# First attention: the score products move ahead of the transposes in three units of four

## The diff under test

In units whose number isn't a multiple of four, score(n+3) is issued before turn(n) instead of after it. In the units that are a multiple of four it stays behind turn(n), the turn of the inverses and the weighing.

```diff
                     for n in range(3):
                         score(n)
                     for n in range(UNITS):
+                        if n % QUAD and n + 3 < UNITS:
+                            score(n + 3)
                         turn(n)
                         if n % QUAD == 0 and n > 0:
                             turn_inverses(n // QUAD - 1)
                             weigh(n // QUAD - 1)
-                        if n + 3 < UNITS:
+                        if n % QUAD == 0 and n + 3 < UNITS:
                             score(n + 3)
                     turn_inverses(UNITS // QUAD - 1)
                     weigh(UNITS // QUAD - 1)
```

## What the kernel has to compute

```python
q = jnp.einsum('bsc,hcd->bhsd', xn, wq)
k = jnp.einsum('btc,hcd->bhtd', yn, wk)
v = jnp.einsum('btc,hcd->bhtd', yn, wv)
a = jax.nn.softmax(jnp.einsum('bhsd,bhtd->bhst', q, k) * D ** (-0.5), axis=-1)
if causal:
    s, t = (a.shape[-2], a.shape[-1])
    mask = (jnp.arange(t)[None, :] > jnp.arange(s)[:, None]).astype(a.dtype)
    a = a * mask
o = jnp.einsum('bhst,bhtd->bhsd', a, v)
```

## The kernel as it stood

| What | Value |
|---|---|
| time, median of 3 runs | 2074.62 us (2074.13 to 2076.19) |
| span of the profiled execution | 2082.0 us |
| first and last score product (L531) | 109.4 and 558.8 us from the start |
| TensorE busy, whole span | 1797.5 us (86%) |
| VectorE busy, whole span | 1276.7 us (61%) |
| ScalarE busy, whole span | 1038.0 us (50%) |
| 480 to 560 us: TensorE, VectorE, ScalarE busy of 80 us | 64.93, 70.88, 70.28 us |

### Its profile

How to read it: one execution, slowest core, us unless ns; L and a number is a source line. 1 busy time by engine, 2 the same in 40 slices (tenths; PEclk the granted TensorE clock), 3 DMA queues, 4 the chain that set the end, 5 groups by cost and what they waited for, 6 DMA issues and landing times. The chain is left out here.

```text
span 2082.0 us, 32325 instructions
## 1 busy us (share of the span) xinstructions
PE 1797.5 (86%) x11428; PEld 1190.9 (57%) x11428; DVE 1276.7 (61%) x2721; ACT 1038.0 (50%) x2198; POOL 698.8 (34%) x1001
## 2 busy tenths in 40 slices
PE   6988888888799897998899989999998998871895
PEld 3455555555566565766566655556666554550795
DVE  5478888898733485233788863258888344977112
ACT  3488888888722264121676741147675211540222
POOL 0022223232333343242465641125565112450322
PEclk9999999999999998999999999999999999995898
DMA  3441111110000100020000002010000000046595
GB/s 117 157 129 42 42 42 42 42 42 1 1 1 0 54 8 1 0 62 26 19 6 5 3 6 66 0 44 1 6 6 6 20 0 16 1 135 152 173 309 168
DMA packets 104896, 101.71 MB, mean 49 GB/s; under 512 B 34896, under 2 KB 88480, under 8 KB 104608
## 3 DMA queue, kind: packets, MB, share of 16 engines
q1 hardware_dynamic: 101664, 95.31, 15.4%
q0 software_dynamic: 3072, 4.34, 1.1%
HBM read 80.60 MB, written 16.92 MB: 47 GB/s over the span
## 5 line engine op out<-in xcount | busy, mean ns | idle before, releaser
L586 DVE TENSOR_REDUCE negmax<-sps 128x1 f32<-128x1024 f32 x256 | 308.3, 1215 | 36.4 <-PE sps L531 31.1
L630 ACT ACTIVATE prob<-sps,negmax 128x1024 f32<-128x1024 f32 x256 | 287.6, 1124 | 22.1 <-DVE negmax L586 18.3
L540 PE MATMUL sps<-ident,prob 128*128 128x128 f32 x1152 | 177.6, 282 | 57.6 <-ACT prob L630 56.6
L540 PEld LDWEIGHTS sps<-ident,prob 128*128 128x128 f32 x1152 | 134.0, 143 | 142.5 <-ACT prob L630 123.3
L1504 POOL TENSOR_TENSOR la_pr<-la_pr,la_ri 128x512 f32<-128x512 f32 x128 | 157.3, 1257 | 159.5 <-DVE la_ri L1567 159.5
L675 POOL TENSOR_TENSOR probT<-probT,after 128x128 f32<-128x128 f32 x256 | 117.0, 457 | 267.8 <-DVE probT L594 192.2
L1754 ACT ACTIVATE la_pr<-la_pr,la_nx 128x256 f32<-128x256 f32 x256 | 126.4, 494 | 127.4 <-DVE la_nx L1608 127.4
L531 PE MATMUL sps<-ks,qs 128*128 128x512 f16 x512 | 162.6, 393 | 10.6 <-DVE ores L606 4.4
L1939 PE MATMUL la_bs<-lf_zT,lfw 128*128 128x512 f32 x352 | 153.0, 594 | 0.0
L1514 POOL TENSOR_TENSOR la_qs<-la_qn,ores 128x256 f32<-128x256 f32 x128 | 113.9, 921 | 89.3 <-DVE la_qn L1621 89.3
L639 ACT COPY probT<-sps 128x512 f32<-128x512 f32 (+1 forms) x192 | 101.9, 531 | 40.4 <-PE sps L540 40.4
(11 more groups left out here) (375 smaller groups left out, 3742.3 us busy)
## 6 DMA issues: line engine op xcount, KB each, us to landing
w1e<-in_fc_T SPq DMA_DIRECT2D x16, 1024.0 KB, 5.7
w2e<-in_fc_T SPq DMA_DIRECT2D x16, 1024.0 KB, 8.9
qs<-q_parts SPq DMA_DIRECT2D x128, 64.0 KB, 1.9
ks<-k_parts SPq DMA_DIRECT2D x128, 64.0 KB, 1.9
q_parts<-parts SPq DMA_DIRECT2D x8, 512.0 KB, 3.6
k_parts<-parts SPq DMA_DIRECT2D x8, 512.0 KB, 3.6
lfw<-in_L_ffn_w SPq DMA_DIRECT2D x6, 640.0 KB
ores<-in_L_ffn_wqkv SPq DMA_DIRECT2D x2, 1536.0 KB, 6.5
```

Source lines behind the costliest of these rows:

```text
L540: mm = pe.transpose(slots[n % 4][:, at * P:(at + 1) * P], prob[:, n % 3, t * P:(t + 1) * P], ident[:])
L586: dve.tensor_reduce(negmax[:, n % 4:n % 4 + 1], slots[n % 4][:], X, ALU.max, negate=True).then_inc(s.max_done, 1)
L630: act.activation(prob[:, n % 3, :], slots[n % 4][:], ACT.Exp, bias=negmax[:, n % 4:n % 4 + 1], accum_out=rowsum[:, tile % 2, n % QUAD:n % ...
```

## On the chip

Change in run time: +1.3%.

The kernel after takes 2106.43 us (median of 4 runs, 2098.62 to 2108.1) against 2075.4 us for the kernel before in the same comparison: ratio 1.0126, 95% interval 1.0086 to 1.0166, so slower by 1.3%. The execution profiled after has a span of 2104.8 us.

What follows compares the result with a forecast made beforehand. The first attention was taken as paced by ScalarE and VectorE, TensorE having slack. Added chain time of 5 us a quad, 40 us over eight quads, all on the path, gave 2113 us, between 2086 and 2136, slower (chance 0.91).

Steps and rivals of the forecast that it cites:

- The link of the ring: First attention, seven-block tile: evacuation, score, turn and hand-overs chain through three units of four, 2.1 us a link, 0.5 more.
- All of it on the path: First attention: the whole 40 us counts, since ScalarE and VectorE both then wait for turns; ScalarE already waits 40.0 us.
- The earlier scores bring little: First attention: a successor tile's fourth score comes a little earlier, but VectorE's 31.1 us wait is mostly for an unmoved score.
- The terms by length of tile: First attention: added us per tile, 1.3 with eight blocks, 1.1 with seven, falling to almost nothing with one; 5 a quad.
- The other side: First attention: chain hides behind exponentials and maxima, earlier scores take half of VectorE's 31.1 us, 2060 us; chance of faster 0.05.

## Review

### Why the prediction was right, and where its size was off

The prediction said: slower, by 38 us, to 2113 us, between 2086 and 2136. Measured were 2106.43 us against 2075.4 us, 31 us more.

**The main cause.** In three of four units the change puts a score product, which needs the copy out of the slot (evacuation) of the unit before, ahead of the transposes of another unit (its turn) on TensorE's in-order queue. Evacuation, score, turn and next evacuation become one ring, which advances one unit in 2.05 us in a tile of seven blocks, where it took 1.59 us before. The stage, from the first to the last score product, went from 449.4 to 479.7 us, 30.3 of the 31.0 us between the two medians. Neither ingredient does it alone: with only the wait for the evacuation ahead of the turn the stage was 2.5 us longer, with only a pair of products of the score's size ahead of the turn and no such wait 5.0 us; with both, and no score product moved at all, it was 34.6 us longer and the kernel took 2106.11 us. The stage can also be cut at the weighings, one stretch for each tile, and counted only where TensorE had its whole clock, which it lacked in parts of the stage before. So counted, the wait alone costs 0.85 us and the pair alone 1.30 us a quad of heads (eight tiles), both together 4.93 us and the change 4.40 us. The Trainium skill, "Trainium Architecture — The Big Picture", section "Inside one NeuronCore", says that each engine has its own instruction stream and that they meet only through semaphores. The trace agrees: a turn whose exponential had been read out at 424.53 us began at 427.25 us, 0.45 us behind a score that had waited for ScalarE until 426.80 us.

**The link of the ring.** Worked out as 0.58 for the evacuation, 0.45 for the score, 0.98 for the turn and about 0.1 for the hand-overs, 2.1 us for seven blocks; measured 2.05 us. Right.

**All of it on the path.** Right: a seven-block tile has two such links after the change, 0.46 us longer each, and took 0.93 us more. ScalarE's wait for turns rose from 40.0 to 77.2 us and VectorE's from 1.3 to 23.3 us, but such a rise is no proof by itself: with the score ahead in the first unit of three only ScalarE's rose to 63.2 us, and the stage was 5.0 us longer.

**The earlier scores bring little.** Right: VectorE's wait for scores was 31.1 us and is 36.5 us. ScalarE's wait for maxima, of which the prediction said nothing, fell by 9 us; that it gained time isn't shown, since ScalarE waits for turns instead.

**The terms by length of tile.** This is where the size was off: 5 us a quad were forecast and 3.73 us measured. About half of what is missing is the terms. At the whole clock the change costs 4.40 us a quad: 1.19, 0.93, 0.89 and 0.71 us with eight to five blocks, where 1.3, 1.1, 0.9 and 0.7 us were forecast, and 0.40, 0.10, 0.16 and 0.02 us with four to one, where it was 0.5, 0.3, 0.2 and nothing. With seven blocks the forecast counted two to three links of 0.5 us in a tile, and there are two of 0.46 us. With the change in the tiles of four blocks and fewer only, these cost 5.4 us over eight quads, not 8 us.

**The clock in the short tiles.** The other half, 0.67 us a quad, had no term: it is granted clock that the execution profiled before lost and the one after didn't. Windows of before, the first two around the start of a one-block tile, the third the whole stage:

```profile
385.00:388.00 3.00, 1.60 (x9) 0.54 (x7) 3.00 (x4) 2.33 (x6) 0.91 (x2) 1.00 0.00 0
390.00:392.00 2.00, 2.00 (x13) 0.89 (x6) 0.95 (x2) 1.06 (x3) 0.33 (x2) 0.50 0.00 0
109.00:559.00 450.00, 374.57 (x4020) 240.77 (x4021) 393.25 (x572) 389.15 (x762) 132.58 (x318) 0.97 0.16 44
```

and of after, inside a one-block tile and the whole stage (columns: window, us, busy time and instructions of TensorE's matmuls, its weight loads, VectorE, ScalarE and GpSimd, granted clock, DMA share, GB/s):

```profile
409.00:412.00 3.00, 1.50 (x8) 0.54 (x6) 3.00 (x4) 2.34 (x6) 0.92 (x2) 1.00 0.38 109
109.00:589.00 480.00, 368.44 (x4021) 239.16 (x4021) 401.70 (x572) 392.96 (x762) 133.96 (x318) 1.00 0.15 41
```

Between 390 and 392 us the mean granted clock of before was 0.50, the lower of the two levels (1.2 of 2.4 GHz), and a pair of score products there took 1.03 us against 0.59. The stretch of the one-block tile took 6.16 to 7.05 us in the first seven quads before; after, at a clock of 1.00 over the stage, 6.19 us in each. The Trainium skill, "TensorE: Matmul & The Clock Gate", section "Part 1: The HAM clock gate", says that the throttled state is the default and that activity lifts it. TensorE was busy 1.60 of 3 us from 385 to 388 us, before the fall, which would fit; but after it was busy only 1.50 of 3 us from 409 to 412 us and kept the whole clock. Why the stage after keeps it, with a busy time no higher, isn't shown.

**The other side.** A gain was given 0.05, on the ground that the ring might hide behind exponentials and maxima. With one block it does hide (0.02 us a tile at the whole clock), with two and three it costs 0.16 and 0.10 us, and in the long tiles, which carry the time, it doesn't hide.

### What to carry to other kernels

On an in-order queue, moving an instruction ahead of another hands its waits to the other: write down what the moved one waits for, follow it to what that waits for, and see whether a ring through the queue now closes. If it does, its length (the sum of the steps, with the time of the moved instruction in it) is the new pace wherever it exceeds what the busiest engine needs for a unit. Here a wait and some work that cost 2.5 and 5.0 us apart cost 34.6 us in the same ring, so both must be tried together. Size such a term from the shortest tiles as well as from the longest, for where the busiest engine is slower than the ring, it is nothing. And compare stretches at the same granted clock: in the means over all quads, the ring's cost of 0.16 us in a two-block tile was hidden by one stretch of before at a clock of 0.76.

### What the runs showed of the hardware

The clock that TensorE is granted varies between executions of one kernel, and the time with it. Of 25 runs of the kernel before on one chip, those with a mean granted clock of 0.960 or 0.961 took 2066.27 to 2069.44 us, those with 0.949 to 0.952 took 2081.02 to 2085.81 us. It also differed in the same code behind this stage: TensorE had half its clock for 24 us in the kernel before (a window of 812 to 836 us, 0.50) and in the kernel after, and the whole clock with the change in the tiles of four blocks and fewer only, whose execution from the end of the stage on took 1508.3 us against 1516.1 us after the change. The ten runs of that kernel lie between 2067.54 and 2070.36 us. That the order in the first attention decides this isn't shown.

A difference of 0.3% in the whole time can come from there. The length of the stage in the trace is nearer to the change, but the clock is in it too, with 5.3 us in the execution profiled before. Stretches between weighings at the whole clock repeat within 0.02 us from quad to quad, and by them the variants can be told apart.
